# The value projection of a graph attention layer: its place in the order of work, and the engine of its low parts

## What was changed

Five value tiles are projected in the score loop, one in each of its last five steps, into banks 4 and 5; ScalarE copies only their high part, and VectorE subtracts straight from PSUM. The other eleven stay around the end of the loop and beside the softmax, with both copies on ScalarE. VectorE makes their low parts in the last stage, four in each five steps, one step at a time. GpSimd's loop is gone. The transposes of the attention now stand behind the first two message tiles of the last stage.

```diff
+        V_EARLY = 5
+
+        def value_bank(v):
+            return bank[4 + v % 2] if v < V_EARLY else bank[V_BANKS[(v - V_EARLY) % 4]]
...
-            for t in range(T):
-                pool.wait_ge(s["xv_r"], t + 1)
-                pool.tensor_tensor(vv_lo[:, cols(t, W)], vv_raw[:, cols(t, W)], vv_hi[:, cols(t, W)].bitcast(F32),
-                                   ALU.subtract).then_inc(s["xv_l"], 1)
...
+                v = t - (T - V_EARLY)
+                if 0 <= v < V_EARLY:
+                    dve.wait_ge(s["xv_c"], v + 1)
+                    dve.tensor_tensor(vv_lo[:, cols(v, W)], value_bank(v)[:, :], vv_hi[:, cols(v, W)].bitcast(F32),
+                                      ALU.subtract).then_inc(s["xv_l"], 1)
...
+                v = V_EARLY + 4 * (t // 5) + t % 5
+                if t % 5 < 4 and v < T:
+                    dve.wait_ge(s["xv_r"], v - V_EARLY + 1)
+                    dve.tensor_tensor(vv_lo[:, cols(v, W)], vv_raw[:, cols(v, W)], vv_hi[:, cols(v, W)].bitcast(F32),
+                                      ALU.subtract).then_inc(s["xv_l"], 1)
...
-            def values(t):
-                act.wait_ge(s["xv_pe"], t + 1)
-                x = bank[V_BANKS[t % 4]]
-                act.activation(vv_hi[:, cols(t, W)], x[:, :], ACT.Copy).then_inc(s["xv_c"], 1)
-                act.activation(vv_raw[:, cols(t, W)], x[:, :], ACT.Copy).then_inc(s["xv_r"], 1)
+            def values(v):
+                act.wait_ge(s["xv_pe"], v + 1)
+                x = value_bank(v)
+                act.activation(vv_hi[:, cols(v, W)], x[:, :], ACT.Copy).then_inc(s["xv_c"], 1)
+                if v >= V_EARLY:
+                    act.activation(vv_raw[:, cols(v, W)], x[:, :], ACT.Copy).then_inc(s["xv_r"], 1)
             for t in range(T):
                 edges(t)
-            values(0)
+                if t >= T - V_EARLY:
+                    values(t - (T - V_EARLY))
+            values(V_EARLY)
             edges(T)
-            for t in range(1, T):
-                values(t)
-                if t == 6:
+            for v in range(V_EARLY + 1, T):
+                values(v)
+                if v == V_EARLY + 4:
                     act.wait_ge(s["sm_e"], 1)
...
             for t in range(T):
                 edges(t)
-            values(0)
+                if t >= T - V_EARLY:
+                    values(t - (T - V_EARLY))
+            values(V_EARLY)
             edges(T)
-            values(1)
-            values(2)
+            values(V_EARLY + 1)
+            values(V_EARLY + 2)
             score(T // 4 - 1)
-            for t in range(3, T - 1):
-                values(t)
-            pe.wait_ge(s["att"], 1)
-            for e in range(EB):
-                ins = pe.transpose(bank[6][:, e * P:(e + 1) * P], sm[:, 3, e * P:(e + 1) * P], ident[:, :])
-            ins.then_inc(s["tr_a"], 1)
-            values(T - 1)
+            for v in range(V_EARLY + 3, T):
+                values(v)
...
-                        pe.wait_ge(s["xv_r"], T - 3 + t)
+                        pe.wait_ge(s["xv_r"], T - V_EARLY)
...
+                if t == 1:
+                    pe.wait_ge(s["att"], 1)
+                    for e in range(EB):
+                        ins = pe.transpose(bank[6][:, e * P:(e + 1) * P], sm[:, 3, e * P:(e + 1) * P], ident[:, :])
+                    ins.then_inc(s["tr_a"], 1)
```

More of the change, by code:

```diff
@@ L1443, in score, with values @@
                 ins.then_inc(s["e_done"], 1)
[L1445 to L1450, removed]
+            def values(v):
+                i = v - V_EARLY
+                if v in (2, 3, 4):
+                    pe.wait_ge(s["xv_l"], v - 1)
+                elif i in (0, 1):
+                    pe.wait_ge(s["xq_c"], T - 1 + i)
+                    pe.wait_ge(s["xq_l"], T - 1 + i)
+                elif i in (2, 3):
+                    pe.wait_ge(s["xv_l"], V_EARLY)
+                elif i >= 4:
+                    pe.wait_ge(s["xv_r"], i - 3)
                 for q in range(4):
-                    ins = mm(bank[V_BANKS[t % 4]][:, q * P:(q + 1) * P], X[:, t * W + q * P:t * W + (q + 1) * P], wval[:, :])
+                    ins = mm(value_bank(v)[:, q * P:(q + 1) * P], X[:, v * W + q * P:v * W + (q + 1) * P], wval[:, :])
                 ins.then_inc(s["xv_pe"], 1)
@@ L1500, in rows @@
                     pe.wait_ge(s["yt_c"], t3 + 1)
-                    if t3 < 2:
-                        pe.wait_ge(s["xv_r"], T - 1 + t3)
                     if past(t3, 4):
```

## The program it belongs to

```python
def _L3_gnn_ref(H, W_lin, W_val, a, W_out, A0, src, dst):
    Xq = (H @ W_lin.T).reshape(bt, n, h, dh)
    Xv = (H @ W_val.T).reshape(bt, n, h, dh)
    e = jnp.einsum('behd,hd->beh', jax.nn.leaky_relu(Xq[:, src] + Xq[:, dst], 0.2), a)
    e = e + jnp.log(A0[src, dst] + EPS)[None, :, None]
    e_t = e.transpose(1, 0, 2)
    m = jax.ops.segment_max(e_t, src, num_segments=n)
    ex = jnp.exp(e_t - m[src])
    attn = ex / jax.ops.segment_sum(ex, src, num_segments=n)[src]
    Vt = Xv[:, dst].transpose(1, 0, 2, 3)
    Y = jax.ops.segment_sum(attn[..., None] * Vt, src, num_segments=n)
    return Y.transpose(1, 0, 2, 3).reshape(bt, n, d) @ W_out.T
x = _layernorm(x + _L3_gnn_ref(x, ...))
```

## The kernel as it stood

| what | us |
|---|---|
| median of 3 runs | 889.41 |
| the profiled execution's own time | 889.68 |
| its span | 887.9 |
| busy PE / DVE / ACT / POOL | 818.8 / 665.2 / 643.5 / 180.8 |
| end of the last score matmuls (TensorE) | 810.69 |
| softmax chain on VectorE | 810.76 to 823.38 |
| `vv_lo` on GpSimd | 808.24 to 831.66 |
| scaling of the first messages begins (VectorE) | 825.83 |

### Profiler output for the unedited kernel

How to read it: one execution, slowest core, us unless ns; L and a number is a source line. 1 busy time by engine, 2 the same in 40 slices (tenths; PEclk the granted TensorE clock), 3 DMA queues, 4 the chain that set the end, 5 groups by cost and what they waited for, 6 DMA issues and landing times.

```text
span 887.9 us, 16683 instructions
## 1 busy us (share of the span) xinstructions
PE 818.8 (92%) x4798; PEld 621.9 (70%) x4798; DVE 665.2 (75%) x1631; ACT 643.5 (72%) x1470; POOL 180.8 (20%) x235
## 2 busy tenths in 40 slices
PE   7999998988899999999999696999999998999895
PEld 6665335988778779998777234766666674499895
DVE  5337796777598888778667985888888886666785
ACT  2555686555697876778555395999999997857697
POOL 1000000110000202000003905554445530115400
PEclk8999999999999999999999798999999999999999
DMA  3243001000000000000000006665556540000023
GB/s 96 84 132 145 0 1 47 1 1 0 25 1 1 3 21 1 1 1 1 1 1 0 0 1 143 144 133 117 118 130 142 121 92 1 1 1 2 13 85 96
DMA packets 37797, 42.26 MB, mean 48 GB/s; under 512 B 5360, under 2 KB 23920, under 8 KB 37232
## 3 DMA queue, kind: packets, MB, share of 16 engines
q1 hardware_dynamic: 36320, 41.17, 18.4%
q10 hardware_dynamic: 1296, 0.42, 0.2%
q0 software_dynamic: 128, 0.00, 0.0%
HBM read 12.21 MB, written 4.19 MB: 18 GB/s over the span
## 4 chain that ended last, share of the span: by engine, by line
PE 55%; DVE 17%; ACT 17%; issue 8%; ACTq 1%; DVEq 0%; DMA 0%; POOL 0%; SPq 0%; POOLq 0%
PE bank L1133 52%; ACT ring L1030 7%; DVE ring L687 2%; PE bank L1367 2%; ACT hl_hi L967 2%; DVE ring L722 1%; DVE hl_lo L732 1%; ACT y_hi L987 1%; DVE ring L756 1%; ACT spl L1063 1%; DVE hl_hi L730 1%; DVE pts L774 1%; ACT ring L948 1%; ACT att_out L1046 1%; DVE ring L710 1%
## 5 line engine op out<-in xcount | busy, mean ns | idle before, releaser
L1010 ACT ACTIVATE ring<-bank,bl 128x512 f32<-128x512 f32 (+1 forms) x252 | 154.4, 656 | 57.5 <-PE bank L1133 55.9
L1030 ACT ACTIVATE ring<-ring,den 128x256 f32<-128x256 f32 x256 | 127.4, 502 | 14.4 <-DVE den L756 14.2
L756 DVE CUSTOM_DVE_ANT_0 ring<-bank,mbias 128x256 f32<-128x256 f32 x256 | 96.2, 418 | 26.7 <-PE bank L1133 26.7
L1133 PE MATMUL bank<-hl_hi,w_hi 128*128 128x512 f32 (+1 forms) x252 | 93.7, 372 | 3.4 <-DVE hl_lo L732 3.4
L1133 PE MATMUL bank<-hl_hi,w_lo 128*128 128x512 f32 (+1 forms) x252 | 93.6, 371 | 0.0
L1133 PE MATMUL bank<-hl_lo,w_hi 128*128 128x512 f32 (+1 forms) x252 | 93.5, 371 | 0.0
L1367 PE MATMUL bank<-ident,ring 128*128 128x128 f32 x512 | 78.3, 276 | 4.6 <-DVE pts L774 1.8
L492 POOL CAST stk<-spl 32x1024 fp32r<-32x1024 f32 x64 | 66.2, 1035 | 79.9 <-DVE spl L792 70.1
L1133 PE MATMUL bank<-stk 128*128 128x256 f32 x256 | 72.3, 365 | 7.3 <-DVE den L756 6.1
L1133 PEld LDWEIGHTS bank<-stk 128*128 128x128 f32 x256 | 41.0, 191 | 36.3 <-DVE den L756 21.2
L1367 PEld LDWEIGHTS bank<-ident,ring 128*128 128x128 f32 x512 | 57.7, 141 | 11.7 <-DVE pts L774 7.3
(11 more groups left out here) (217 smaller groups left out, 2112.8 us busy)
## 6 DMA issues: line engine op xcount, KB each, us to landing
stk<-spl SPq DMA_DIRECT2D x192, 128.0 KB, 2.4
ring<-in_x_tok SPq DMA_DIRECT2D x32, 128.0 KB, 2.2
X<-in_x_feat SPq DMA_DIRECT2D x4, 1024.0 KB, 7.8
out_x<-ring SPq DMA_DIRECT2D x32, 128.0 KB, 1.8
ring<-in_wih_t SPq DMA_DIRECT2D x4, 256.0 KB, 2.6
ring<-in_whh_t SPq DMA_DIRECT2D x4, 256.0 KB, 2.9
adjs<-in_adj SPq DMA_DIRECT2D x1, 256.0 KB, 2.9
adjt<-in_adj_t SPq DMA_DIRECT2D x1, 256.0 KB, 3.3
```

What stands on the lines that cost most here:

```text
L756: ins = dve.tensor_tensor_reduce(pr(j0)[:, h * N:(h + 1) * N], bank[3 + j0 % 2][:, h * N:(h + 1) * N], mbias[:, r, h, :], -1.0, -NEG, ALU. ...
L1010: act.activation(ring[:, 2 * gate + u, 0:width], bank[2 * gate + u][:, 0:width], ACT.Tanh if gate == 2 else ACT.Sigmoid, bias=bl[:, p - 1, ...
L1030: ins = act.activation(pr(j0)[:, h * N:(h + 1) * N], pr(j0)[:, h * N:(h + 1) * N], ACT.Exp, scale=-1.0, bias=den[:, j0, h:h + 1], accum_ou ...
L1133: return pe.matmul(o, l, r, start=first, stop=last)
```

## A guess before measuring

TensorE was taken to bound the score loop and the last stage, with a path through ScalarE and VectorE between them. The terms 4.7 - 2.7 - 0.2 = +1.8 us on 889.4 gave 891.2 us, range 888.8 to 893.4.

## Timing with the edit

The kernel needs nearly the same time, 0.23% more.

The changed kernel takes 891.11 us (median of 20 runs), the kernel before 888.87 beside it (20 runs): ratio 1.0023, 95% interval 1.0015 to 1.0032. It is 2.0 us slower by the ratio and 2.2 by the medians, and the profiled execution took 891.24 us with a span of 889.4.

A forecast was written before the change was run, and what follows sets the result against it.

The forecast's parts named there:

- Five value tiles in a full score loop put the score's end 4.7 us later: Score loop: TensorE has no free time, a value tile costs it about 0.94 us, so five delay the score's end 4.7 us.
- ScalarE's copies, eight tiles behind the score instead of thirteen, end 9.4 us behind it: Behind the score: ScalarE pays two 0.49 us copies a tile; the exponential and eight tiles end near 9.4 us.
- Two message tiles, the transposes and the attention's copy follow, so that scaling begins 12.4 us behind the score and the gain is 2.7: Behind ScalarE's copies: message tiles 1.9 us, transposes and attention copy 1.0; scaling about 12.4 us behind the score, gaining 2.7.
- the forecast's +1.8: Whole kernel: the forecast's net loss, 4.7 - 2.7 - 0.2 = +1.8 us on 889.4.
- VectorE's softmax chain shrinks without GpSimd beside it: Softmax behind the score: VectorE's chain, 12.6 us before, should shrink; its subtraction took 1.42 us beside GpSimd, 0.68 alone.
- The first low part comes 0.2 us sooner behind the scaling: Start of the last stage: first low part 2.75 us after scaling begins instead of 3.0, one new subtraction included.
- Eleven low parts fit into the last stage: Last stage: eleven subtractions near 0.65 us fill VectorE's free time, about 0.65 a 3.2 us step, without holding TensorE.
- The way named for a slower result: Softmax chain does not shrink (scaling 13.9 us behind score); eleven subtractions each push the last stage 0.15 us: 894.3 us.

## Looking back

### Why the prediction was right

The forecast was 891.2 us in a range of 888.8 to 893.4; 891.11 was measured. The main cause of the 2 us is the place of the attention's transposes: put ahead of the first message tile, with all else as changed, they bring the time to 888.83 us, that of the kernel before. The mechanism of the forecast held, but for the clock, which it left out. That the time was met within 0.1 us is in part luck. The forecast added 1.8 us to 889.4, and 2.2 more than 888.87 was measured; in the traces the change costs 2.85 us with the clock fallen, and with the clock kept up 1.25.

**Five value tiles in a full score loop put the score's end 4.7 us later: held, 4.47.** TensorE was busy 10.00 us of 10 in that loop before and after, and the same distance, from the first score matmuls to the end of the last, went from 26.66 to 31.13 us. With eight tiles there instead of five it went to 33.78: 0.88 us a tile.

**ScalarE's copies, eight tiles behind the score instead of thirteen, end 9.4 us behind it: held, 9.37.** The first message tile starts 9.42 us behind the score's end instead of 13.84 (824.53 against 810.69 in the trace of before), 4.42 us nearer. So the swap of TensorE time in the loop for ScalarE time behind it was even, 4.47 against 4.42. With eight tiles in the loop it was even again, 2.65 more against 2.94: the kernel took 890.52 us.

**Two message tiles, the transposes and the attention's copy follow, so that scaling begins 12.4 us behind the score and the gain is 2.7: right in kind, 13.07 and 2.07 in the trace.** Here the 2 us are lost. The attention was ready at 821.45, but its transposes stand behind the two message tiles, which wait for ScalarE until 823.19; its copy began at 826.42. Before, scaling began 1.30 us behind the start of the first message tile, after 3.65. With the transposes put ahead of the first message tile, and all else as changed, it was 1.31 and the kernel took 888.83 us, ratio 0.9998 (0.9986 to 1.0010) to the kernel before: the whole loss was gone, while the score still ended 4.5 us later. The forecast counted this order as a term and did not see that it decides the outcome.

One rival was not tested. Before, each of the first two message tiles waited only until ScalarE had emptied its own PSUM bank (`T - 3 + t` in the diff); in the changed kernel both wait for all eleven tiles (`T - V_EARLY`), though their banks are free with the ninth and the tenth. The forecast took that wait as it was written. At ScalarE's pace of 0.98 us a tile the ninth is copied near 821.2, and TensorE had done its last value tile at 821.15. So an estimate from these rows is that the first message tile could start near 821.3 instead of 823.23 and scaling, 2.86 us behind it as at full clock, near 824.2 instead of 826.88, with the transposes left where they are. It is shown that the order alone brings the loss back; that nothing else could is not.

**The clock was not in the sum.** Behind the 2.08 us wait the granted clock fell from 1.00 to 0.50 for some 6.7 us, and the end of the first two message tiles, the transposes, the third tile and the first sums by node ran at half speed; that is why 13.07 stands where 12.4 was forecast. With the wait filled by eight matmuls the clock stayed at 1.00, scaling began 12.28 us behind the score's end and the traced first output tile came 1.63 us earlier, but the median was 891.36 us, no better. So the clock costs time in that trace and, if the filling kept it up in every execution, is not the main cause of the median; that run's interval of 1.1 us either way leaves room for a part of it, and how often the changed kernel falls to the lower clock was not settled. At full clock the first output tile comes 1.26 us later than before (49.00 against 47.74 us from the first score matmuls), near the forecast's +1.8.

**VectorE's softmax chain shrinks without GpSimd beside it: held.** From the score's end to the attention it took 12.7 us before and 7.6 after; with the eleven subtractions back on GpSimd 11.5, and the kernel took 893.14 us. Little of that reached the end, because ScalarE's copies and the order behind them bound the stretch; the attention lay ready for 4.97 us.

**The first low part comes 0.2 us sooner behind the scaling: held,** 2.62 us instead of 2.96, which is 0.34.

**Eleven low parts fit into the last stage: held.** From the first output tile to the end it was 56.13 us before and 56.09 after, and 56.12 with those subtractions taken out of it. VectorE there went from 7.97 to 9.21 us busy in 10.

The way named for a slower result, a chain that does not shrink and a pushed last stage, did not occur; neither half did.

### What to carry to other kernels

Moving work from behind a full loop into it is a swap, and its price can be read from the trace beforehand: 0.94 us of TensorE for 0.98 us of ScalarE a tile were forecast here, and 0.88 for 0.98 came out. What decides is then whether the stretch behind can use what it gets back: look at what in the new order stands ahead of a result that is ready sooner, and where an engine works its instructions in program order, as TensorE did here while the attention lay ready, put the instruction whose input is ready first, first. When work moves, look at each wait again too: one that asked for just enough before can ask for more than is needed after. When an engine's chain gets shorter by 5 us and the end does not move, find in the timeline how long its result lay waiting; here that one idle time, 4.97 us, named the instruction to move.

### What the runs showed of the hardware

GpSimd's subtractions slowed VectorE by the kind of its operands. With GpSimd working beside it the softmax's 128x256 tensor operations on two SBUF inputs took 0.75 to 1.34 us, alone 0.42; a pair of scans 2.30 against 1.42; the reciprocal, with one input, took 1.75 us in both, and the addition that reads one input from PSUM 0.42 in both. The Trainium skill, "GPSIMD Engine Reference", section "1. Specifications", says that GpSimd shares its SBUF interfaces with VectorE and contends with VectorE's instructions that have two SBUF inputs (or run in a two-port mode); these numbers agree with it for two inputs. The size of the loss is from the traces.

TensorE's granted clock fell to 0.50 shortly after a wait of 2.08 us in one trace and after one of 2.76 us in another, and did not fall after waits of 1.83 us (the kernel before) and 1.81 us (eight tiles in the score loop). The length of the wait alone does not decide it: after a wait of 1.84 to 1.90 us that all six traces have near 235 us, in an earlier layer, the clock fell in three of them (after 1.84, 1.84 and 1.90) and stayed in three (after 1.84, 1.87 and 1.88). Two of them, with the wait filled and with eight tiles in the loop, each as the first matmul behind that wait and the stretch that follows (the clock is the third number from the end):

```profile
234.73 0.39 PE L1147 MATMUL bank<-adj_hi,y_hi 128*128 128x256 f32 x1 [1.84 <-DVE y_lo L695]
236.00:238.00 2.00, 2.00 (x9) 1.83 (x9) 0.06 (x1) 0.59 (x1) 0.00 (x0) 0.50 0.00 0
...
234.09 0.39 PE L1147 MATMUL bank<-adj_hi,y_hi 128*128 128x256 f32 x1 [1.84 <-DVE y_lo L695]
236.00:238.00 2.00, 2.00 (x11) 1.59 (x10) 1.06 (x1) 1.98 (x2) 0.00 (x0) 1.00 0.59 135
```

At 0.50 a matmul of the message tiles followed the one before by about 0.21 us instead of 0.12. The Trainium skill, "TensorE: Matmul & The Clock Gate", section "Part 1: The HAM clock gate", names two states, 1.2 and 2.4 GHz, and puts the lower one down to an idle engine; the traces agree with the two levels.
